# One transformer block on one core: the second attention's values divided with features on partitions

## The chip, the core and the metric

One Trainium2 chip; the kernel runs on one of its cores, with five engines: PE (TensorE, matmuls and transposes), DVE (VectorE), ACT (ScalarE), POOL (GpSimd) and SP, whose queue issues all transfers here. The metric is the device time of one execution in microseconds. Every number of this section and the next ones comes from the kernel before.

## The reference

For each of 16 batches x of 512 tokens by 128 features, in fp32 (`ln` is a layer norm without weights):

```
x = x + attn_a(ln(x))     # linear attention, 16 heads of 64: q = softmax over d, k = softmax over tokens,
                          #   context = q^T k, out = context v, then w_out, b_out
x = x + ffn(ln(x))        # r = sigmoid(xr W_r), k = xk W_k, out = r * (relu(k)^2 W_v);
                          #   xr, xk mix each token with the one before it (mu_r, mu_k)
x = x + attn_b(ln(x))     # 16 heads of 8, rotary embedding, softmax(q k^T / sqrt 8) v, then W_O
x = x + ffn(ln(x))        # the same ffn
```

## The kernel before

The block is a software pipeline over batches, written out by hand. A step i works on up to five batches at once, one stage each: batch a=i has its q and k of the first attention made (`proj_half`, `exp_half`, `context`), s=i-1 finishes that attention and runs the first FFN (f1), l=i-2 is projected for the second attention (h3, q, k, v), b=i-3 goes through scores, exponentials and weighted values, e=i-4 is divided by the softmax sums, multiplied by W_O and run through the second FFN (f2). Steps 0 to 2 fill, steps 16 to 19 drain (`draining(i)`, no batch a). Each step has 16 units n. In a unit of a full step PE runs three projection matmuls into bank 4, four score matmuls into banks 0 to 3 and four weighting matmuls of the unit before into bank 6 ("the fixed part" below), then whatever the step's plan hangs on that unit; ACT takes two exponentials. `places(i)` says in which unit some pieces stand (`v1`: the value product of f1). Other units stand in the code (`n == 12`). Each engine executes its own instructions strictly in the order written; `hold` makes it wait until a batch's signal has a count.

Values are weighted transposed: bank 6 gathers, per half u of the heads, 128 rows (16 for each of 8 heads) by 512 tokens. v32 holds 8 value columns for each head and a column of ones, so that one of the rows is the softmax sum. DVE copies the bank to U[u] (`pv_copy`), PE transposes it (`u_transposes`, four fp32 matmuls), DVE divides with tokens on partitions (`normalise`: reciprocal of 32 sums, product to c_tok), and after both halves PE transposes c_tok (`c_transposes`), ACT copies it to cT (`cT_copy`) and PE multiplies by W_O (`heads_out`, L1453). The first half is transposed at the end of unit 15, the second in unit 1, c_tok in unit 2, heads_out stands in unit 5. x2 of f1 leaves `end_ffn1`; the next step's `ln_norm(2, ...)` makes h3 (tile h) of it, which `h3_transposes` reads in unit 0.

Bank 4 is shared by the projections, k and r of both FFNs, and c_tok's transposes; bank 7 by the remaining transposes, the value products and the projection of batch l. In the drain DVE also does bank copies (L893) and mixing that ACT does in full steps.

Of the kernel before, what the change touches and what calls it, by code (L numbers as in the profile page):

```python
# [15 lines left out]
P = 128  # L16
# [20 lines left out]
def hybrid_block(nc, x, w_qkv, w_out, b_out, W_Q, W_K, W_V, W_O, W_r, W_k, W_v, mu_r, mu_k,  # L37
# [21 lines left out]
    with ExitStack() as ctx:  # L59
# [84 lines left out]
        cT = sb("cT", [P, N])  # L144
        w_sq = [[h[:, :] for h in kq_halves[2 * t:2 * t + 2]] for t in range(2)]
# [61 lines left out]
        for pre in ("b", "g"):  # L207
# [3 lines left out]
                ("s_mm", 16), ("s_exp", 16), ("pv", 16), ("pv_sb", 2), ("u_T", 2), ("u_norm", 4),  # L211
# [13 lines left out]
        def places(i):  # L225
# [5 lines left out]
            return Places(c1=8, T=2, M=3, Y=4, h1T=5, h3T=0, pb=3, hT1=7, k1=9, r1=10, kT=11, qT=12, v1=13, mid=5)  # L231
# [24 lines left out]
        def _(sp):  # L256
# [122 lines left out]
        def _(pool):  # L379
# [38 lines left out]
            def v_copy(z, j, p):  # L418
                pool.tensor_tensor(v32[p][:, :, :, 0:DB], qkv_sb[:, :, 2 * D:W3].rearrange("p c (h d) -> p c h d", h=HB),
# [27 lines left out]
            def clear_values():  # L447
# [3 lines left out]
                for t in range(2):  # L451
                    pool.memset(v32[t][:, :, :, DB:DB + 1], 1.0).then_inc(v0_ok.sem, 1)
# [118 lines left out]
        def _(act):  # L571
# [51 lines left out]
            def gates(f, j):  # L623

                hold(act, f["r"], j)
                act.activation(f["gate_sb"][:, :, :].rearrange("p c d -> p (c d)"), PS[:, 4, :], ACT.Tanh, scale=0.5)\  # L626
# [76 lines left out]
            def fused(i, p):  # L703
# [7 lines left out]
                for n in range(16):  # L711
# [6 lines left out]
                    if n == 2 and E:  # L718
                        cT_copy(z, e)
# [70 lines left out]
        def _(dve):  # L790
# [165 lines left out]
            def pv_copy(z, b, u):  # L956
                hold(dve, z["pv"], b, 8 * u + 8)
                hold(dve, z["u_T"], b, u - 1)
                dve.tensor_copy(U[u][:, :], PS[:, 6, :]).then_inc(z["pv_sb"].sem, 1)  # L959

            def normalise(z, b, u):
# [3 lines left out]
                dve.reciprocal(den_rcp[:, :, :], src[:, :, :, DB]).then_inc(z["u_norm"].sem, 1)  # L965
                hold(dve, z["u_norm"], b, 2 * u + 1)
                dve.tensor_tensor(c_tok[:, :, 64 * u:64 * u + 64].rearrange("p c (h d) -> p c h d", h=8),
                                  src[:, :, :, 0:DB], den_rcp[:, :, :].unsqueeze(3).to_broadcast([P, NC, 8, DB]),
                                  ALU.mult).then_inc(z["u_norm"].sem, 1)

# [86 lines left out]
            def fused(i, p):  # L1057
# [17 lines left out]
                if E:  # L1075
                    normalise(z, e, 1)
# [24 lines left out]
                if S:  # L1101
                    ln_norm(1, s, x1, hn1)
                if E and draining(i):
# [6 lines left out]
                if B:  # L1110
# [35 lines left out]
                if B:  # L1146
                    normalise(z, b, 0)
# [67 lines left out]
        def _(pe):  # L1215
# [134 lines left out]
            def ffn_r(f, j):  # L1350
                hold(pe, f["mix"], j)
                hold(pe, f["relu"], j)
                for c in range(NC):
                    mm = pe.matmul(PS[:, 4, c * D:(c + 1) * D], f["mixed"][0][:, c * P:(c + 1) * P], WrT,  # L1354
# [173 lines left out]
            def fused(i, p):  # L1528
# [7 lines left out]
                for n in range(16):  # L1536
                    if A:
# [4 lines left out]
                        if E and n == 3:  # L1542
                            hold(pe, z["ct_sb"], e)
# [8 lines left out]
                        if E and n == 13:  # L1552
                            hold(pe, f2["gate"], e)
# [15 lines left out]
                    if n == 0 and L and at.h3T == 0:  # L1569
                        hold(pe, z["u_norm"], e, 2)  # L1570
                        h3_transposes(l)
                    if n == 1 and E:
                        if L:
                            hold(pe, h3_sp, l)
                        else:
                            hold(pe, z["u_norm"], e, 2)
                        u_transposes(z, e, 1)
                    if n == 2 and E:
                        if A:
                            hold(pe, ph_exp, a, 3)  # L1580
                        else:
                            hold(pe, ph_exp, NB - 1)
# [250 lines left out]
```

## Time and profile before

| | us |
|---|---|
| runs, median (3 runs) | 1062.75 |
| lowest, highest | 1061.67, 1063.92 |
| the profiled execution | 1061.35 |
| its span in the trace | 1059.6 |
| PE busy | 970.6 (92%) |
| ACT busy | 773.4 (73%) |
| DVE busy | 630.9 (60%) |
| POOL busy | 422.1 (40%) |
| mean granted PE clock | 0.977 |

All times in the trace are from the span's start, which lies 1.75 us inside the profiled execution's own time. Busy time is the union of an engine's instructions; matmuls overlap, so the start of one to the start of the next tells more than their durations. "Idle before" names how long the engine had nothing in work ahead of an instruction and whose end let it go. Full steps repeat every 61.0 us; the step taken as a sample below begins with unit 0 at 470.01, and the units ahead of it belong to the step before.

### The profile page before, as it was taken

The page shows a single profiled execution, that of the slowest core. Times are in us where ns is not written, and L with a number is a line of the kernel's source. Part 1 is how long each engine was busy: PE and PEld are TensorE (multiplying, and loading weights), DVE is VectorE, ACT ScalarE, POOL GpSimd, SP SyncE. Part 2 cuts the span into 40 slices and gives each one's busy share as a digit, 9 for nine tenths or more (in the row PEclk, how much of TensorE's full clock was granted, in tenths as well). Part 3 has the DMA queues.
Part 4 walks back from the last instruction along what each step waited for, and adds up shares of the span by engine and source line. Part 5 has one row for each costly group of instructions (what it writes and reads, how often), then busy time and mean ns, then how long its engine had stood idle before and what let it go on. Part 6 is the DMA issues. An engine that isn't in the chain of part 4 may idle for free.

```text
span 1059.6 us, 21453 instructions
## 1 busy us (share of the span) xinstructions
PE 970.6 (92%) x8311; PEld 534.4 (50%) x8311; DVE 630.9 (60%) x1520; ACT 773.4 (73%) x895; POOL 422.1 (40%) x306
## 2 busy tenths in 40 slices
PE   5987989999999999999999999999999999898983
PEld 3775435455554545545454554545454554443332
DVE  5666536575565657565564756656465755675332
ACT  4655776878788787868778787877878787676870
POOL 4757252624434362534335262542526234223000
PEclk9998999999999999999999999999999999998995
DMA  5002212223131222323122222312222231322210
GB/s 171 26 13 92 59 60 66 75 61 100 50 97 44 72 64 63 96 56 96 40 71 71 66 85 60 101 31 81 66 66 70 61 91 44 97 57 84 70 41 15
DMA packets 61938, 72.25 MB, mean 68 GB/s; under 512 B 12289, under 2 KB 38786, under 8 KB 61826
## 3 DMA queue, kind: packets, MB, share of 16 engines
q1 hardware_dynamic: 61826, 70.75, 23.3%
q8 instruction: 71, 1.16, 0.5%
q14 instruction: 41, 0.34, 0.1%
HBM read 16.19 MB, written 20.97 MB: 35 GB/s over the span
## 4 chain that ended last, share of the span: by engine, by line
PE 67%; DVE 12%; ACT 12%; issue 5%; POOL 2%; SPq 1%; DMA 1%; ACTq 0%; DVEq 0%; POOLq 0%
PE PS L1437 17%; PE PS L1254 8%; PE PS L1393 7%; PE PS L1256 5%; PE PS L1255 5%; PE PS L1249 5%; PE PS L1310 4%; ACT work L585 4%; PE PS L1354 3%; PE PS L1361 3%; PE PS L1331 3%; PE PS L1348 2%; ACT hn L612 2%; ACT k_relu L621 1%; ACT gate L626 1%
## 5 line engine op out<-in xcount | busy, mean ns | idle before, releaser
L585 ACT ACTIVATE work<-PS 128x2048 f32<-128x2048 f32 x208 | 390.6, 1878 | 0.8 <-PE PS L1393 0.4
L1437 PE MATMUL PS<-work,v 128*32 128x512 f32 x2048 | 275.9, 611 | 6.4 <-DVE U L959 5.9
L579 ACT ACTIVATE work<-PS 128x512 f32<-128x512 f32 x256 | 152.0, 597 | 176.9 <-PE PS L1256 174.7
L384 POOL TENSOR_TENSOR rs<-ve,half_neg 128x4 f32<-128x4 f32 x64 | 65.3, 1020 | 367.8 <-DVE ve L806 367.8
L397 POOL TENSOR_TENSOR work<-work,q_rcp 128x1024 f32<-128x1024 f32 x64 | 121.9, 1904 | 146.7 <-DVE q_rcp L858 146.7
L1254 PE MATMUL PS<-wqk,h1h 128*128 128x512 f32 x256 | 121.8, 476 | 25.5 <-ACT gate L626 13.4
L1393 PE MATMUL PS<-q_st,k_st 32*128 32x512 f32 x832 | 106.1, 499 | 0.1
L1256 PE MATMUL PS<-wqk,h1l 128*128 128x512 f32 x256 | 102.3, 400 | 0.0
L1255 PE MATMUL PS<-wqk,h1h 128*128 128x512 f32 x256 | 101.8, 397 | 0.0
L1310 PEld LDWEIGHTS PS<-work 128*64 128x64 f32 x2048 | 65.4, 138 | 42.5 <-ACT work L579 33.9
L855 DVE TENSOR_REDUCE q_sum<-work 128x16 f32<-128x1024 f32 x64 | 77.7, 1213 | 12.4 <-ACT work L579 11.9
L1393 PEld LDWEIGHTS PS<-q_st,k_st 32*128 32x128 f32 x832 | 40.0, 183 | 77.0 <-issue 71.3
L1310 PE MATMUL PS<-work 128*64 128x64 f32 x2048 | 74.2, 226 | 3.0 <-POOL work L397 3.0
L1437 PEld LDWEIGHTS PS<-work,v 128*32 128x32 f32 x2048 | 40.5, 108 | 70.2 <-issue 62.4
L407 POOL TENSOR_TENSOR k_act<-k_relu 128x512 f32<-128x512 f32 x32 | 33.3, 1042 | 103.6 <-ACT k_relu L621 103.6
L1254 PEld LDWEIGHTS PS<-wqk,h1h 128*128 128x128 f32 x256 | 48.8, 191 | 46.9 <-ACT gate L626 18.7
L590 ACT ACTIVATE work<-PS 128x1024 f32<-128x1024 f32 x48 | 49.3, 1026 | 29.3 <-PE PS L1410 29.1
L928 DVE CAST k_hi<-PS 128x512 fp32r<-128x512 f32 x16 | 11.1, 692 | 88.1 <-PE PS L1249 88.1
L1256 PEld LDWEIGHTS PS<-wqk,h1l 128*128 128x128 f32 x256 | 48.8, 190 | 11.3
L874 DVE TENSOR_TENSOR x<-PS,xr 128x512 f32<-128x512 f32 x16 | 10.9, 683 | 68.1 <-PE PS L1337 68.1
L1255 PEld LDWEIGHTS PS<-wqk,h1h 128*128 128x128 f32 x256 | 49.4, 193 | 1.0
L592 ACT ACTIVATE work<-PS 128x1024 f32<-128x1024 f32 x48 | 49.2, 1024 | 0.0
(149 smaller groups left out, 1645.3 us busy)
## 6 DMA issues: line engine op xcount, KB each, us to landing
qkv_scratch<-qkv_sb SPq DMA_DIRECT2D x16, 768.0 KB, 3.6
k_st<-k_hi SPq DMA_DIRECT2D x128, 64.0 KB, 2.1
k_st<-k_lo SPq DMA_DIRECT2D x128, 64.0 KB, 2.1
q_st<-q_hi SPq DMA_DIRECT2D x128, 64.0 KB, 2.1
q_st<-q_lo SPq DMA_DIRECT2D x128, 64.0 KB, 2.1
xa<-in_attn_a_x SPq DMA_DIRECT2D x16, 256.0 KB, 3.0
xr<-in_attn_a_x SPq DMA_DIRECT2D x16, 256.0 KB, 2.9
x_scratch<-x SPq DMA_DIRECT2D x16, 256.0 KB, 2.0
```

Source lines behind the costliest of these rows:

```text
L384: pool.tensor_tensor(rs[:, :], ve[:, :], half_neg[:, :], ALU.pow).then_inc(rstd[n].sem, 1)
L397: pool.tensor_tensor(q3, q3, q_rcp[:, :].unsqueeze(2).to_broadcast([P, HA, DA]), ALU.mult)\
L579: act.activation((EQ, EK)[r // 2][c % 2][:, (r % 2) * 512:(r % 2) * 512 + 512], PS[:, bank, :], ACT.Exp)\
L585: act.activation(probs[n % 2], PS[:, 0:4, :], ACT.Exp).then_inc(z["s_exp"].sem, 1)
L855: dve.reduce_sum(q_sum[:, :], EQ[c % 2].rearrange("p (h d) -> p h d", h=HA), AX_X).then_inc(q_rc.sem, 1)
L1249: mm = pe.transpose(PS[:, bank, c * P:(c + 1) * P], src(c), ident[:, :])
L1254: pe.matmul(dst, w[0], h[0], start=True, stop=False)
L1255: pe.matmul(dst, w[0], h[1], start=False, stop=False)
L1256: return pe.matmul(dst, w[1], h[0], start=False, stop=stop)
L1310: mm = pe.matmul(PS[s * DA:s * DA + DA, 5, t * DA:t * DA + DA], EK[c % 2][:, cols], EQ[c % 2][:, cols], start=(c == 0 and t == 0), stop=(c ...
L1393: mm = pe.matmul(PS[:, h, :], k_st[g % 2][rows, kc * P:(kc + 1) * P], q_st[g % 2][rows, :], start=True, stop=True, tile_position=(32 * h, 0))
L1437: mm = pe.matmul(PS[32 * h:32 * h + 32, 6, :], v_flat[p][:, kc, at:at + 32], probs[n % 2][:, h, :], start=(n % 8 == 0), stop=(n % 8 == 7), ...
```

## The change

v32 gets values and ones in turn (even and odd columns), so that in U[u] every even row is a value and the odd row behind it the matching softmax sum. Two transfers on SP for each half take the even and the odd rows to `parted`, 64 partitions each: values and sums then lie on the same partitions, features in the order that the permuted W_O has. `divide` is a DVE reciprocal of 128x512 and a product, which writes cT. The transposes of U and c_tok, normalise and cT_copy are gone from the main path. r of f2 goes to bank 7 in unit 13 (before: bank 4, unit 12), the value product of f1 moves from unit 13 to 14 in steps 4 and later, that of f2 from 14 to 15. In draining steps the first half's bank copy comes ahead of the norm for f2.

```diff
+        parted = sb("parted", [P, 2, N])
...
-            return Places(c1=8, T=2, M=3, Y=4, h1T=5, h3T=0, pb=3, hT1=7, k1=9, r1=10, kT=11, qT=12, v1=13, mid=5)
+            return Places(c1=8, T=2, M=3, Y=4, h1T=5, h3T=0, pb=3, hT1=7, k1=9, r1=10, kT=11, qT=12, v1=14, mid=5)
...
+            def part_values(z, j, u):
+
+                if u == 0:
+                    hold(sp, z["ct_sb"], j - 1)
+                hold(sp, z["pv_sb"], j, u + 1)
+                for t in range(2):
+                    sp.dma_start(parted[64 * u:64 * u + 64, t, :], U[u][t:P:2, :]).then_inc(z["c_in"].sem, 16)
...
                     stack_k(z, b, 1)
                     stack_q(z, b, 1)
+                if there(e):
+                    part_values(z, e, 1)
+                if there(b):
                     stack_k(z, b, 2)
                     stack_q(z, b, 2)
...
                     stack_k(z, b, 3)
                     stack_q(z, b, 3)
+                    part_values(z, b, 0)
...
-                    if n == 2 and E:
-                        cT_copy(z, e)
...
-                    if n == 12 and E:
+                    if n == 13 and E:
                         hold(act, f2["x"], e - 1, 1)
-                        gates(f2, e)
+                        gates(f2, e, 7)
...
+            def divide(z, j):
+                hold(dve, z["c_in"], j)
+                dve.reciprocal(parted[:, 1, :], parted[:, 1, :]).then_inc(z["c_rcp"].sem, 1)
+                hold(dve, z["c_rcp"], j)
+                hold(dve, z["o_mm"], j - 1)
+                dve.tensor_tensor(cT[:, :], parted[:, 0, :], parted[:, 1, :], ALU.mult).then_inc(z["ct_sb"].sem, 1)
...
-                if E:
-                    normalise(z, e, 1)
...
                 if A:
                     hold(dve, ph_exp, a, 2)
                     q_sums(a, 0)
+                if E:
+                    divide(z, e)
...
+                if B and draining(i):
+                    pv_copy(z, b, 0)
                 if E and draining(i):
                     ln_norm(3, e, x3, hn2)
...
-                    if n == 12 and E:
-                        if A:
-                            hold(pe, ph_exp, a, 13)
-                        ffn_r(f2, e)
...
-                    if n == at.v1 and S:
+                    if n == 13 and E:
                         if L:
                             hold(pe, z["split"], l)
+                        ffn_r(f2, e, 7)
+                    if n == at.v1 and S:
+                        if E:
+                            hold(pe, f2["gate"], e)
+                        else:
+                            hold(pe, z["split"], l)
                         ffn_v(f1, s)
-                    if n == 14 and E:
+                    if n == 15 and E:
```

On PE, in a full step from the end of unit 12 on (the first five rows behind a product are the next unit's fixed part), this stood before: r of f2, q's transposes, unit 13, and the value product of f1 (k_act).

```order
L1354 MATMUL PS<-W7T,mixed_r 128x128 x4
L1249 MATMUL PS<-ident,qk_rot 128x128 x4
L1254 MATMUL PS<-wqk,h1h 128x512
L1255 MATMUL PS<-wqk,h1h 128x512
L1256 MATMUL PS<-wqk,h1l 128x512
L1393 MATMUL PS<-q_st,k_st 128x512 x4
L1437 MATMUL PS<-work,v_1 32x512 x4
L1361 MATMUL PS<-W7T,k_act 128x128 x4
```

Now, from the start of unit 13 on:

```order
L1276 MATMUL PS<-wqk,h1h 128x512
L1277 MATMUL PS<-wqk,h1h 128x512
L1278 MATMUL PS<-wqk,h1l 128x512
L1416 MATMUL PS<-q_st,k_st 128x512 x4
L1460 MATMUL PS<-work,v_1 32x512 x4
L1377 MATMUL PS<-W7T,mixed_r 128x128 x4
L1276 MATMUL PS<-wqk,h1h 128x512
L1277 MATMUL PS<-wqk,h1h 128x512
L1278 MATMUL PS<-wqk,h1l 128x512
L1416 MATMUL PS<-q_st,k_st 128x512 x4
L1460 MATMUL PS<-work,v_1 32x512 x4
L1384 MATMUL PS<-W7T,k_act 128x128 x4
```

r of f2 stands behind unit 13's fixed part and the value product of f1 one fixed part further back.

On DVE in the first draining step (16), from h3's split to the mixing, before (qkv_sb copies are batch l's bank copies, x<-PS,xr is add_x1, x<-PS,x_back is add_x3):

```order
L918 TENSOR_TENSOR h3l<-PS,h3h 128x512
L965 RECIPROCAL den_rcp<-PS 128x32
L967 TENSOR_TENSOR c_tok<-PS,den_rcp 128x4x64
L893 COPY qkv_sb<-PS 128x384 x2
L874 TENSOR_TENSOR x<-PS,xr 128x512
...
L893 COPY qkv_sb<-PS 128x384
L813 TENSOR_SCALAR hn<-x,mom,rs 128x128 x8
L959 COPY U<-PS 128x512
L887 TENSOR_SCALAR mixed_k<-PS,mu 128x512
```

Now:

```order
L930 TENSOR_TENSOR h3l<-PS,h3h 128x512
L905 COPY qkv_sb<-PS 128x384 x2
L988 RECIPROCAL parted<-parted 128x512
L991 TENSOR_TENSOR cT<-parted 128x512
L886 TENSOR_TENSOR x<-PS,xr 128x512
...
L905 COPY qkv_sb<-PS 128x384
L825 TENSOR_SCALAR hn<-x,mom,rs 128x128 x4
L974 COPY U<-PS 128x512
L825 TENSOR_SCALAR hn<-x,mom,rs 128x128 x4
L899 TENSOR_SCALAR mixed_k<-PS,mu 128x512
```

The division stands between two bank copies and add_x1, and the copy of bank 6 between the norms of the two FFNs.

## Rows read from the trace of the kernel before

**Rows 1.** Windows, one full step: PE, PEld, DVE, ACT, POOL busy; clock; DMA; GB/s.

```profile
440.00:501.00 61.00, 58.83 (x520) 32.31 (x518) 37.99 (x93) 47.85 (x53) 25.89 (x19) 1.00 0.25 70
```

**Rows 2.** Timeline of PE: start, us, engine, line, op, tiles, count, idle before.

```profile
459.75 0.50 PE L1254 MATMUL PS<-wqk,h1h 128*128 128x512 f32 x1 [0.31 <-ACT gate L626]
...
462.07 1.16 PE L1361 MATMUL PS<-W7T,k_act 128*128 128x128 f32 x8
...
469.60 0.66 PE L1249 MATMUL PS<-ident,U 128*128 128x128 f32 x4
470.01 0.47 PE L1254 MATMUL PS<-wqk,h1h 128*128 128x512 f32 x1
...
473.39 0.66 PE L1249 MATMUL PS<-ident,h 128*128 128x128 f32 x4
...
476.54 0.66 PE L1249 MATMUL PS<-ident,U 128*128 128x128 f32 x4 [0.37 <-DVE h3l L918]
...
498.67 0.66 PE L1249 MATMUL PS<-ident,hn 128*128 128x128 f32 x4
```

**Rows 3.** Timeline of DVE, the same stretch.

```profile
471.24 1.35 DVE L813 TENSOR_SCALAR h<-x,mom,rs 128x128 f32<-128x128 f32 x4
...
489.73 0.69 DVE L874 TENSOR_TENSOR x<-PS,xr 128x512 f32<-128x512 f32 x1 [5.22 <-PE PS L1337]
...
496.29 1.12 DVE L813 TENSOR_SCALAR hn<-x,mom,rs 128x128 f32<-128x128 f32 x4
```

**Rows 4.** Timeline of POOL, the same stretch.

```profile
468.14 1.91 POOL L397 TENSOR_TENSOR work<-work,q_rcp 128x1024 f32<-128x1024 f32 x1 [0.42 <-DVE q_rcp L858]
470.00 1.73 POOL L402 TENSOR_TENSOR xr<-xr,b_all 128x512 f32<-128x512 f32 x1
```

**Rows 5.** Timeline of SP's queue, and transfers: count, KB each, us to landing.

```profile
475.76 1.23 SPq L309 DMA_DIRECT2D q_st<-q_lo  x2
...
qkv_scratch<-qkv_sb SPq DMA_DIRECT2D x16, 768.0 KB, 3.6
k_st<-k_hi SPq DMA_DIRECT2D x128, 64.0 KB, 2.1
```

**Rows 6.** Lines of DVE, asked singly: ns min/median/max, first and last start.

```profile
L866 DVE RECIPROCAL z_rcp<-z_sum x16: 203/203/206, 39.2 to 900.3; 128x8 f32<-128x8 f32 x16
...
L858 DVE RECIPROCAL q_rcp<-q_sum x64: 253/253/254, 23.4 to 894.3; 128x16 f32<-128x16 f32 x64
...
L903 DVE SCALAR_TENSOR_TENSOR out_sb<-gated,x x16: 692/1880/1953, 224.7 to 1052.2; 128x512 f32<-128x512 f32 x16
```

**Rows 7.** Timeline of DVE in the drain.

```profile
913.56 0.69 DVE L874 TENSOR_TENSOR x<-PS,xr 128x512 f32<-128x512 f32 x1 [0.40 <-PE PS L1337]
...
919.48 6.58 DVE L813 TENSOR_SCALAR hn<-x,mom,rs 128x128 f32<-128x128 f32 x8
...
1030.46 0.69 DVE L959 COPY U<-PS 128x512 f32<-128x512 f32 x1 [0.78 <-PE PS L1437]
```

**Rows 8.** Timeline of PE in the drain.

```profile
972.71 1.94 PE L1437 MATMUL PS<-work,v 128*32 128x512 f32 x8 [3.61 <-DVE U L959]
...
1034.33 1.84 PE L1453 MATMUL PS<-W7T,cT 128*128 128x128 f32 x8 [0.78 <-ACT cT L635]
```

**Rows 9.** Timeline of ACT in the drain.

```profile
998.53 0.60 ACT L635 ACTIVATE cT<-PS 128x512 f32<-128x512 f32 x1
```

**Rows 10.** Timeline of PE in the filling and the first full step.

```profile
122.48 0.63 PE L1249 MATMUL PS<-ident,h 128*128 128x128 f32 x4 [2.21 <-DVE h L813]
...
168.23 0.63 PE L1249 MATMUL PS<-ident,h 128*128 128x128 f32 x4 [1.75 <-DVE h L813]
```

**Rows 11.** Windows, PE alone: stretch, busy, granted clock, DMA share, GB/s.

```profile
123.00:126.00 3.00, 3.00 (x11) 0.53 0.79 250
126.00:129.00 3.00, 3.00 (x22) 0.90 0.03 12
...
168.00:171.00 3.00, 2.75 (x19) 1.00 0.35 87
```

More of the change, by code:

```diff
@@ L621, in relu, with gates @@
                 act.activation(k_relu[:, :], PS[:, 4, :], ACT.Relu).then_inc(f["relu"].sem, 1)
-            def gates(f, j):
+            def gates(f, j, bank=4):
                 hold(act, f["r"], j)
-                act.activation(f["gate_sb"][:, :, :].rearrange("p c d -> p (c d)"), PS[:, 4, :], ACT.Tanh, scale=0.5)\
+                act.activation(f["gate_sb"][:, :, :].rearrange("p c d -> p (c d)"), PS[:, bank, :], ACT.Tanh, scale=0.5)\
                    .then_inc(f["gate"].sem, 1)
@@ L957, in pv_copy @@
                 hold(dve, z["pv"], b, 8 * u + 8)
-                hold(dve, z["u_T"], b, u - 1)
+                if z is att[0]:
+                    hold(dve, z["c_in"], b - 1)
+                else:
+                    hold(dve, z["u_T"], b, u - 1)
                 dve.tensor_copy(U[u][:, :], PS[:, 6, :]).then_inc(z["pv_sb"].sem, 1)
@@ L1109, in fused @@
                     q_sums(a, 2)
-                if B:
+                if B and not draining(i):
                     pv_copy(z, b, 0)
@@ L1551, in fused @@
                             hold(pe, f2["relu"], e)
-                        if E and n == 13:
-                            hold(pe, f2["gate"], e)
                         proj_half(a, p, n, not B)
@@ L1569, in fused @@
                     if n == 0 and L and at.h3T == 0:
-                        hold(pe, z["u_norm"], e, 2)
+                        hold(pe, f1["x"], s - 1, 1)
+                        hold(pe, f2["x"], e - 1, 1)
                         h3_transposes(l)
[L1572 to L1578, printed above, removed]
-                        if A:
-                            hold(pe, ph_exp, a, 3)
-                        else:
-                            hold(pe, ph_exp, NB - 1)
-                            hold(pe, f2["gate"], e - 1)
-                        c_transposes(z, e)
                     if n == 2 and S:
                         if E:
-                            hold(pe, z["u_norm"], e)
+                            hold(pe, h3_sp, l)
                         else:
@@ L1605, in fused @@
                             hold(pe, t_ev, s)
-                        elif n == at.pb:
-                            hold(pe, z["u_norm"], e)
                         proj_b(l, n - at.pb)
@@ L1617, in fused @@
                     if n == 6 and at_batch(i, NB + 2):
-                        hold(pe, z["ct_sb"], e)
+                        hold(pe, f2["gate"], e - 1)
                         norm_transposes()
@@ L1641, in fused @@
                         else:
-                            hold(pe, z["ct_sb"], e)
+                            hold(pe, ph_exp, NB - 1)
+                            hold(pe, f2["gate"], e - 1)
                         ffn_k(f1, s)
@@ L1649, in fused @@
                         else:
-                            hold(pe, z["u_norm"], e)
+                            hold(pe, f2["x"], e - 1, 1)
                         ffn_T(f2, 3, e)
@@ L1661, in fused @@
                         else:
-                            hold(pe, z["ct_sb"], e)
+                            hold(pe, f2["gate"], e - 1)
                         ffn_k(f2, e)
@@ L1689, in fused @@
                         context(a, 2)
-                    if n == 15 and B:
-                        if E:
-                            hold(pe, f2["x"], e, 1)
-                        elif S:
-                            hold(pe, f1["x"], s, 1)
-                        u_transposes(z, b, 0)
             def guarded_a(j, p):
```

27 lines of the change are left out of this document (12 added, 15 removed).

## The prediction

> **What bounds the kernel now.** I read the stage windows first, then the TensorE (PE) timeline of one step, then VectorE (DVE), GpSimd (POOL) and the DMA queue in the same stretch, and last the drain. The window of one step shows PE busy for 58.83 us of 61.00 and ACT for 47.85 [rows 1]: PE sets the pace, and every PE idle gap is time. In the step I use, unit 12 ends near 459.7 us and the next step begins at 470.01. The gaps that matter stand in the PE rows [rows 2]: 0.31 us on the second FFN's gate ahead of unit 13, 0.37 us on h3l ahead of a U transpose. There is none ahead of the h transposes at 473.39, and that is the point on which this case turns: they read h, which DVE had finished only at 472.59 (471.24 plus 1.35) [rows 3]. The slack there is 0.8 us.
>
> **What PE loses in work.** Twelve fp32 transposes a step go. A set of four costs what it moves the next start by: 469.60 to 470.01, 0.41 us; I take the same for the second U set and for the c_tok set [rows 2]. With the two gaps: 3 x 0.41 + 0.31 + 0.37 = 1.91 us a step. The gate gap goes because r of the second FFN no longer sits in bank 4, which the next projection needs; the h3l gap goes because what now waits for h3l is the w_out product, a unit later. If nothing else moved, 12 steady steps would give 23 us.
>
> **What the later value products cost.** x2 of a batch needs the first FFN's value product, and h3 needs x2. That product started at 462.07, in unit 13 [rows 2]; it now comes one unit later. A unit's fixed part is 462.07 - 459.75 = 2.32 us; less the vanished gap of 0.31 us, the product starts 2.01 us later. Behind it DVE works without a break: the gate product, x2, its statistics, a q sum, the other gate product, out_sb, h until 472.59, 10.52 us from product to h [rows 2, 3]. Taking normalise's two short instructions (between the bias add's start at 470.00 and h at 471.24) out of this chain gives nothing: out_sb takes 1.88 us in the median against 0.69 us at least, since POOL's q_hat ran from 468.14 to 470.05, and h, started at 471.24, was then held by POOL's bias add, 470.00 to 471.73: its four instructions took 1.35 us where hn's took 1.12 [rows 3, 4, 6]. POOL's two instructions are triggered from the same chain and move with it. So h is ready at 472.59 + 2.01 = 474.60. PE, with 0.31 and 0.41 us saved by then, would be there at 473.39 - 0.72 = 472.67. It waits 1.93 us, part of it already ahead of the context product, which needs q_hat.
>
> The Trainium skill ("SBUF — State Buffer", section "SBUF: two separate sides") has the DVE and GpSimd port pair as an exclusive lock, held for a whole instruction. By that rule the first h instruction after out_sb still meets the waiting bias add; the rows just read agree (1.88 against 0.69 us). Without the lock the chain would be about 1 us shorter, which is the case of the first rival.
>
> Steady step: -1.91 + 1.93 = +0.02 us. Unit 2 then follows unit 1 with nothing between them, where its scores wait for an exponential; that can add up to 0.2 us. I take +0.1 us, 12 times: **+1 us**, with ends of -12 (h a full 1.0 us earlier) and +4.
>
> **Transfers and division, steady.** SP issues in order. Before, its eight stacking transfers ended at 476.99 (475.76 plus 1.23 for two, so 0.6 us each) [rows 5]. They stand behind the store of out_sb, now 2.01 us later: 479.0. The two new transfers follow, to 480.3; a 64 KB stacking transfer lands 2.1 us from issue [rows 5], so the second of these (128 KB) lands at about 481.8. At least one such time, at most that of the 768 KB store, 3.6 us [rows 5]: 481.8 to 483.3. Reciprocal has two rows: 8 elements 203 ns, 16 elements 253 ns [rows 6], 6.25 ns an element, so 203 + 504 x 6.25 = 3.35 us for 512. Bounds: 0.69 us, as any 128x512 pass [rows 6], and 13 us, if 203 ns for 8 went on in proportion (25 ns each), which the second row contradicts; I hold 3.35 to be near since the slope is a measured one, and reckon with 4.4 as its top, the slope read a third too low. The product of two SBUF operands is 0.69 us, taken from the same row. cT is then ready near 485.9, and the next batch's statistics and h end about 490.1.
>
> Who waits for that: add_x1 started at 489.73 when PE had its product [rows 3], so DVE is 0.4 us late there. The next need on PE is hn at 498.67; hn was complete at 497.41 [rows 2, 3]. Slack 1.26 us: hidden. A transfer 1.5 us slower and a reciprocal at 4.4 us come to 0.4 + 1.5 + 1.05 = 2.95 us, and overdraw it by 1.7 us a step, and that is a rival.
>
> The Trainium skill ("VectorE: DVE Perf Modes", section "First, the fixed hardware budget") gives the reciprocal's divide operation a repeat count of 8; if that means 8 cycles of 0.96 GHz an element it would be an estimate of 4.3 us for 512. The rows (6.25 ns, 6 such cycles) speak against it; by the rule the steady step would still hide it.
>
> **Filling.** The first step with all parts had a PE wait of 1.75 us for h [rows 10] and one for h3l, and its chain does not change (v stays in unit 14 there). Three sets of transposes and the h3l wait go, POOL's rs holds h as before: **-1.4 us**.
>
> **Drain, step 16.** DVE's order changes twice. The reciprocal stands ahead of add_x1, which started at 913.56 straight behind a bank copy [rows 7]. With 3.35 + 0.69 us put in, less the 0.40 us that DVE had waited there for PE, add_x1 is 3.6 us later, and so are both statistics, POOL's rotation and hn (919.48, eight instructions in 6.58 us, held by POOL) [rows 7]. PE's heads product waits for x1 and cT. Then the bank copy, now ahead of the second half of hn, needs a weighting that PE reaches only after the first hn; the four hn instructions behind it (1.12 us where POOL is quiet [rows 3]) come ahead of the mixing that fed PE. So PE's FFN part starts 3.6 + 1.1 = **4.7 us** late. Bounds: 1.5 if the reciprocal is short, 7 if it is 4.4 us and PE's clock falls.
> Step 17: the reciprocal delays the heads product by 2.1 us, but the bank copy placed first ends a PE wait of 3.61 us ahead of 972.71 [rows 8] of which hn, still held by POOL, gives back only part; I take 0, from +2 to -3. Step 18: ACT's cT copy (0.60 us) [rows 9] and one set of transposes that it waited for go, **-1.1 us**.
>
> **Tail.** Before: the last bank copy ends at 1031.15, heads starts at 1034.33, 3.18 us [rows 7, 8]. After: second issue 0.65 us after the copy, 2.1 us to land, 3.35 reciprocal, 0.69 product, 0.15 to start: 6.94 us, so **+3.8 us** (+1 to +6). Nothing hides it.
>
> **Sum.** +1 - 1.4 + 4.7 + 0 - 1.1 + 3.8 = +7.0 us on the profiled execution's 1061.35 us (span 1059.6 and 1.75 us around it, which I leave as it is): 1068.4. That execution lies 1.4 us under the median of the runs; the change is added to the median: 1062.75 + 7.0 = 1069.8.
>
> **Rivals.**
> 1. Faster: the chain to h shortens. If h's instructions take the port ahead of POOL's bias add, or POOL's two instructions fall otherwise, h comes up to 1.0 us earlier (most of the 1.24 us from 470.00 to 471.24) and PE's wait shrinks by as much: 12 x 1.0 = 12 us less, 1058. It decides from 7.0 / 12 = 0.6 us a step on, where the steady gain outweighs filling, drain and tail. For it: the DVE time that normalise frees. Against: the bias add already waited when out_sb ended.
> 2. Slower: TensorE's clock. Behind an idle of 2.21 us at 122.48 the granted clock was 0.53 for 3 us and 0.90 for 3 more, nearly all of the first stretch at the level of 1.2 GHz [rows 10, 11]; the idle of 1.75 us at 168.23 was followed by no such stretch [rows 10, 11]. My new wait is 1.93 us, broken by one short product, between these. A fall gives 3 x 0.47 + 3 x 0.10 = 1.7 us less of full clock. In half of the steps that is +10 us: 1080; in all, +20: 1090.
> 3. Slower: transfers and reciprocal late together, 1.7 us a step above: +20 us, 1090.
> 4. No change: the drain's waits overlap more than I add up and the steady step gains 0.3 us: 1063.
>
> **Chances.** Forecast 0.48 (own range 1065 to 1074), clock 0.20, late division 0.06, no change 0.13, chain shorter 0.13. A measurement of this kernel can tell about 0.2%, 2.1 us. The forecast is slower nearly throughout; faster 0.14, same 0.17, slower 0.69. Range 1059 to 1084.
>
> **What would show it.** Right: an idle gap of about 1.5 us (2 with the one at the context product) on PE ahead of the h transposes in each steady step, released by DVE h; none on the second FFN's gate; a step still of 61.0 us; reciprocals of 3.3 us; heads product some 7 us after the last bank copy. Wrong: steps of 60 us or less (rival 1), windows behind the h transposes with granted clock under 1 (rival 2), PE waiting for hn or the next batch's h (rival 3), or a reciprocal of 0.7 us, which would take about 8 us of drain and tail away.

## The result, and the profile after

| | before | after |
|---|---|---|
| runs, median us | 1063.14 (4 runs) | 1078.47 (4 runs) |
| lowest, highest | 1061.67, 1063.92 | 1076.79, 1080.01 |
| ratio, 95% interval | | 1.0146, 1.0122 to 1.0169 |
| the profiled execution, its span | 1061.35, 1059.6 | 1076.79, 1075.0 |
| mean granted PE clock | 0.977 | 0.974 |

The change costs 15.3 us; I had forecast 7.0. A second set of five runs of the changed kernel (e13 below) gives 1.0155, 1.0133 to 1.0176. The profiled execution of after is the shortest of its nine.

The full steps went as forecast. PE's timeline around the sampled step boundary (columns as in rows 2):

```profile
458.17 1.16 PE L1377 MATMUL PS<-W7T,mixed_r 128*128 128x128 f32 x8
...
461.39 1.16 PE L1384 MATMUL PS<-W7T,k_act 128*128 128x128 f32 x8
...
469.50 1.15 PE L1332 MATMUL PS<-work 128*64 128x64 f32 x32 [0.32 <-POOL work L411]
472.04 0.63 PE L1271 MATMUL PS<-ident,h 128*128 128x128 f32 x4 [1.38 <-DVE h L825]
```

The gate gap of [rows 2] is gone, and in its place PE waits 0.32 us for q_hat and 1.38 us for h. DVE in the same stretch:

```profile
468.03 1.88 DVE L915 SCALAR_TENSOR_TENSOR out_sb<-gated,x 128x512 f32<-128x512 f32 x1
469.83 2.06 DVE L825 TENSOR_SCALAR h<-x,mom,rs 128x128 f32<-128x128 f32 x4
...
478.79 3.35 DVE L988 RECIPROCAL parted<-parted 128x512 f32<-128x512 f32 x1 [2.00 <-DMA parted<-U]
```

h starts as soon as out_sb is done, 1.80 us behind out_sb's start where it was 2.53 before (468.71 to 471.24), so normalise's absence does free 0.7 us of DVE. Then h takes 2.06 us where [rows 3] had 1.35, and those 0.7 us are gone again. The reciprocal is 3.35 us. The step as one window (columns as in rows 1), and the two stretches that answer to [rows 11]:

```profile
123.00:126.00 3.00, 2.84 (x20) 1.25 (x18) 2.84 (x13) 2.11 (x4) 1.01 (x1) 1.00 0.79 224
...
168.00:171.00 3.00, 2.84 (x21) 1.03 (x19) 2.90 (x6) 2.63 (x3) 0.00 (x0) 1.00 0.37 123
448.94:509.93 60.99, 57.64 (x506) 31.16 (x506) 40.14 (x91) 47.45 (x52) 25.83 (x19) 1.00 0.27 79
```

60.99 us again: PE works 1.2 us less and waits as much more, at full granted clock. The two short stretches ran at full clock too, and the first of them had not in [rows 11], although PE had waited 2.18 us for h just ahead of it, as before (2.21). In other executions with the same filling the clock did fall there (e6, e13), so that part of the filling's gain is not the change's doing. So the whole loss lies in the drain. I cut it at the heads products of steps 15 to 19, which both kernels have (PE windows: stretch, length, busy, clock, DMA, GB/s). Before:

```profile
858.23:915.44 57.21, 54.08 (x497) 1.00 0.24 68
915.44:961.00 45.56, 42.47 (x281) 0.93 0.29 82
961.00:1004.27 43.27, 37.74 (x246) 0.92 0.28 77
1004.27:1034.33 30.06, 25.15 (x177) 1.00 0.15 40
1034.33:1059.60 25.27, 8.73 (x30) 0.57 0.07 16
```

After:

```profile
855.96:915.99 60.03, 53.14 (x486) 1.00 0.25 73
915.99:969.60 53.61, 42.74 (x269) 0.90 0.27 79
969.60:1013.16 43.56, 35.76 (x234) 0.95 0.31 90
1013.16:1050.20 37.04, 25.88 (x160) 0.87 0.14 44
1050.20:1075.00 24.80, 8.96 (x30) 0.50 0.06 16
```

201.4 us have become 219.0, 17.7 more; the rest of the kernel is 2.3 us shorter. (In the profile of e13, the same kernel in its longest execution, the drain is 223.0 us: the second stretch 56.2, the third 45.0, the others within 0.2 us of these.) Length less busy time is PE's idle time: 33.2 us before, 52.6 after, 19.4 more. Busy time fell by only 1.7 us, although four batches' transposes are gone, since more of it ran at the lower clock (in the fourth stretch 0.87 where it was 1.00). PE in the drain:

```profile
915.99 1.70 PE L1476 MATMUL PS<-W7T,cT 128*128 128x128 f32 x8 [2.19 <-DVE x L886]
...
927.12 1.09 PE L1271 MATMUL PS<-ident,hn 128*128 128x128 f32 x4 [4.85 <-DVE hn L825]
...
955.47 0.63 PE L1271 MATMUL PS<-ident,h 128*128 128x128 f32 x4 [1.91 <-DVE h L825]
...
969.60 1.13 PE L1476 MATMUL PS<-W7T,cT 128*128 128x128 f32 x8 [2.16 <-DVE cT L991]
...
1013.16 2.04 PE L1476 MATMUL PS<-W7T,cT 128*128 128x128 f32 x8 [2.04 <-DVE cT L991]
...
1050.20 2.04 PE L1476 MATMUL PS<-W7T,cT 128*128 128x128 f32 x8 [8.67 <-DVE cT L991]
```

Every heads product stands behind a wait; before, only the last one did, 0.78 us [rows 8]. In exchange the wait of 3.61 us [rows 8] is gone. What DVE did meanwhile:

```profile
908.73 0.56 DVE L905 COPY qkv_sb<-PS 128x384 f32<-128x384 f32 x1 [6.74 <-PE PS L1278]
...
911.26 3.34 DVE L988 RECIPROCAL parted<-parted 128x512 f32<-128x512 f32 x1
...
915.25 0.68 DVE L886 TENSOR_TENSOR x<-PS,xr 128x512 f32<-128x512 f32 x1
...
921.36 5.62 DVE L825 TENSOR_SCALAR hn<-x,mom,rs 128x128 f32<-128x128 f32 x4
...
1008.93 3.35 DVE L988 RECIPROCAL parted<-parted 128x512 f32<-128x512 f32 x1 [8.06 <-DMA parted<-U]
...
1042.06 0.69 DVE L974 COPY U<-PS 128x512 f32<-128x512 f32 x1
1045.98 3.35 DVE L988 RECIPROCAL parted<-parted 128x512 f32<-128x512 f32 x1 [3.23 <-DMA parted<-U]
```

In step 16 DVE sat idle for 6.74 us and then divided ahead of add_x1. In step 18 it was idle for 8.06 us, but on a transfer. SP's queue shows why:

```profile
1000.04 0.39 SPq L324 DMA_DIRECT2D out<-out_sb  x1
...
1005.49 1.23 SPq L320 DMA_DIRECT2D parted<-U  x2
...
1042.78 1.10 SPq L320 DMA_DIRECT2D parted<-U  x2
```

U had been copied by 1000.9; the store of out_sb and eight stacking transfers (k_st and q_st, the scores' operands) stood ahead of its two.

### The profile page after: what moved, and what is told of

It reads as the page before. It is cut to its first block, busy times and chain, and to the rows that moved or that the text cites. A ratio compares the mean times of both kernels' runs of the same rounds, so it can differ in the third digit from the quotient of the medians.

```text
span 1075.0 us, 21043 instructions
## 1 busy us (share of the span) xinstructions
PE 952.6 (89%) x8119; PEld 516.4 (48%) x8119; DVE 668.7 (62%) x1488; ACT 764.5 (71%) x879; POOL 421.5 (39%) x306
## 4 chain that ended last, share of the span: by engine, by line
PE 59%; DVE 17%; ACT 13%; issue 6%; POOL 2%; SPq 1%; DMA 1%; DVEq 0%; ACTq 0%
PE PS L1460 16%; PE PS L1276 7%; ACT work L599 6%; PE PS L1416 6%; PE PS L1278 5%; PE PS L1277 5%; PE PS L1271 4%; PE PS L1377 3%; DVE h L825 3%; PE PS L1353 3%; DVE q_sum L867 2%; PE PS L1384 2%; PE PS L1370 2%; DVE gated L910 2%; PE PS L1332 2%
## 5 line engine op out<-in xcount | busy, mean ns | idle before, releaser
L988 DVE RECIPROCAL parted<-parted 128x512 f32<-128x512 f32 x16 | 53.6, 3348 | 42.5 <-DMA parted<-U 42.5
L604 ACT ACTIVATE work<-PS 128x1024 f32<-128x1024 f32 x48 | 49.3, 1026 | 42.3 <-PE PS L1433 42.3
L910 DVE SCALAR_TENSOR_TENSOR gated<-gate,PS 128x512 f32<-128x512 f32 x32 | 21.2, 664 | 78.6 <-PE PS L1384 78.6
```

The source lines that it names most:

```text
L988: dve.reciprocal(parted[:, 1, :], parted[:, 1, :]).then_inc(z["c_rcp"].sem, 1)
```

## The experiments

All are timed against the kernel before on the same chip; "ratio" is to it, with a 95% interval.

**Does the reciprocal's length reach the drain?** e1 leaves the reciprocal out and multiplies by 1.0 in its place:

```diff
-                dve.reciprocal(parted[:, 1, :], parted[:, 1, :]).then_inc(z["c_rcp"].sem, 1)
+                dve.tensor_scalar(parted[:, 1, :], parted[:, 1, :], 1.0, None, ALU.mult).then_inc(z["c_rcp"].sem, 1)
```

> The changed kernel, with the 128x512 reciprocal of the divisors replaced by a multiplication of the same 128x512 values by 1.0, so the output is values times divisors instead of the quotient; every wait and transfer stays. The reciprocal takes 3.35 us, such a pass 0.7 us at most, so 2.65 us less each time. Theory A (the reciprocal's length is what the drain and the tail pay for, in steps 16, 17, 18 and the last one): about 4 x 2.65 = 10 us less than the changed kernel's 1078.5, so 1067 to 1070, and some half-clock stretches behind the heads product gone; steady step unchanged at 61.0 us, because there the division is hidden. Theory B (the place of the division and its transfers in the queues is what costs, not its length; only the tail has the reciprocal on the path): 2.65 us less, 1076. Theory C (the division is not hidden in the steady steps either): another 0.4 us in each of 12 steps, 1063 or less.

1063.9 us, ratio 1.0008 (0.9999 to 1.0017), 14.6 less than after. The pass took 0.43 us, so each reciprocal lost 2.93 us, four of them 11.7. Theory A, and more than its sum: PE waits for no heads product in steps 16 to 18 any more, and the half clock behind it in step 18 went too. The steady step stayed at 61.0.

**Where did the steady gain go?** e2, the division alone (the gates and the holds, not shown, follow the products):

```diff
-            return Places(c1=8, T=2, M=3, Y=4, h1T=5, h3T=0, pb=3, hT1=7, k1=9, r1=10, kT=11, qT=12, v1=14, mid=5)
+            return Places(c1=8, T=2, M=3, Y=4, h1T=5, h3T=0, pb=3, hT1=7, k1=9, r1=10, kT=11, qT=12,
+                          v1=13 if early(i) else 14, mid=5)
+
+        def early(i):
+
+            return i >= 4
...
+                    if n == 12 and E and early(i):
+                        if A:
+                            hold(pe, ph_exp, a, 13)
+                        ffn_r(f2, e)
...
-                    if n == 13 and E:
+                    if n == 13 and E and not early(i):
...
-                    if n == 15 and E:
+                    if n == (14 if early(i) else 15) and E:
```

> The division with features on partitions alone: r of the second FFN goes back to bank 4 in unit 12, the first FFN's value product to unit 13, the second's to unit 14, in every step from step 4 on. Theory A (in the changed kernel the steady step saved 1.9 us of PE work and gave it back as a wait for h, because the products came a unit later): PE's wait of 1.38 us ahead of the h transposes and 0.32 us ahead of the context product go, the wait on the second gate (0.31 us) returns, the steady step is 59.5 us instead of 61.0, 12 x 1.45 = 17 us, and 1 to 2 us in step 17; 1078.5 - 18.5 = 1060 (1057 to 1063). Theory B (the step is held by something else, ScalarE's exponentials or the division that is then late for hn): the step stays at 60.5 to 61.0 us and the time at 1073 to 1078. Theory C (the gap comes back elsewhere, on the gate or ahead of unit 0): 1066 to 1072.

1058.2 us, ratio 0.9946 (0.9933 to 0.9960). The heads products are 59.6 us apart (before 60.95), 1.37 a step. Theory A. PE's rows there: the gate gap is back, and the h transposes wait for nothing.

```profile
453.74 0.50 PE L1281 MATMUL PS<-wqk,h1h 128*128 128x512 f32 x1 [0.31 <-ACT gate L645]
...
467.00 0.66 PE L1276 MATMUL PS<-ident,h 128*128 128x128 f32 x4
```

**What holds h?** e3:

```diff
-                if S:
+                if S and not (A and E):
                     add_bias(s)
                 if A:
                     q_hats(a, 0)
+                if A and E:
+                    add_bias(s)
```

> The changed kernel with one POOL instruction moved in the full steps: the bias add (1.72 us) stands behind the first q_hat of the next step instead of ahead of it, so it no longer runs while DVE wants to normalise h. Theory A (h's four instructions take 2.06 instead of 1.12 us only because of this instruction; h is what PE waits for): h is ready 0.9 us earlier, PE's wait ahead of the h transposes falls from 1.38 to about 0.5 us, 12 x 0.9 = 11 us less: 1067.5. Theory B (h is held by something else, or out_sb's 1.88 us is what counts, which POOL's q_hat sets): nothing, 1078. Theory C (the bias add then holds DVE or POOL at the start of the step, where q sums, q_hat and the reciprocal run): context or hn late, 1080 or more.

1069.8 us, ratio 1.0068 (1.0054 to 1.0082), 8.7 less than after. Theory A: h takes 1.10 us, PE waits 0.42 us for it, and most steps are 60.05 us.

```profile
467.10 1.88 DVE L917 SCALAR_TENSOR_TENSOR out_sb<-gated,x 128x512 f32<-128x512 f32 x1
468.90 1.10 DVE L827 TENSOR_SCALAR h<-x,mom,rs 128x128 f32<-128x128 f32 x4
```

**Is the loss in the drain alone?** e4: in every place that touches batch j the old path is taken for batches 12 to 15. From step 15 on, r and the value products stand in the units of the kernel before, and the drain's bank copy is behind hn again.

```diff
+        def old(j):
+            return j >= NB - 4 and there(j)
...
-                if E:
+                if E and not old(e):
                     divide(z, e)
...
+                if E and old(e):
+                    normalise(z, e, 1)
```

> The changed kernel in full steps up to 14; batches 12 to 15, whose division falls into the draining steps, go through the transposes and the token-wise division of the kernel before, with the value products and r in the units of the kernel before from step 15 on, and the bank copy behind hn again. Theory A (filling gains 2.4 us, the steady steps nothing, and the drain and the tail lose all of the rest): 1063.1 - 2.4 - 0.5 = 1060 (1058.5 to 1062). Theory B (part of the loss sits in the steady steps, hidden in my reading of one step): 1064 to 1072.

1060.6 us, ratio 0.9978 (0.9968 to 0.9988). Theory A: full steps 61.0 us, the drain's five stretches within 0.25 us of before's, so filling and the full steps bring 2.4 us.

**Length or place?** e5 moves `divide` ahead of the first projection copy in draining steps, e6 also moves the transfers ahead of the stacks:

```diff
+                if E and draining(i):
+                    divide(z, e)
                 if L and draining(i):
                     p_copy(l, 0)
...
+                if there(e) and draining(i):
+                    part_values(z, e, 1)
                 if there(b):
                     stack_k(z, b, 1)
                     stack_q(z, b, 1)
```

> The changed kernel; in the draining steps DVE divides ahead of the first two projection copies instead of behind them; the transfers stay behind the eight stacking transfers on SP. In the changed kernel DVE was idle for 6.74 us (step 16) and 5.27 us (step 17) ahead of the first projection copy, and the values had landed 3 us before it in step 16. Theory A (what the drain pays for is the place of the reciprocal, ahead of what PE waits for): in step 16 it runs from 906.3 to 909.7, the first projection copy comes 1.6 us late and add_x1 about 2.5 us early; in step 17 the values land at 962.9 behind the stacks, so the copies there are 4 us late; steps 16 and 17 together -1 to -3 us: 1075.5 to 1077.5. Theory B (order on DVE does not matter as long as 3.35 us must be spent): 1078.5. Theory C (the projections are then late on PE, and the clock falls once more): 1080 to 1083.

1074.7 us, ratio 1.0116 (1.0094 to 1.0137); the runs spread from 1070.8 to 1078.6. 3.7 us less than after, with overlapping intervals, and 0.8 us beyond theory A's range.

> As the run before, and in the draining steps the two transfers of the values go ahead of the eight stacking transfers on SP. Theory A (place and queue are the cause; the reciprocal is fully hidden in the idle time ahead of the first projection copy in steps 16 and 17 and ahead of heads in step 18, and only the tail keeps its 3.35 us): 3.6 us less in step 16, 2.2 in 17, 2.0 and its half-clock stretch of some 2 us in 18, less about 1 us for stacks that are late for unit 4: 1069 to 1072. Theory B (the reciprocal's length costs wherever it stands): 1076 to 1078. Theory C (the stacks, 1.2 to 2.4 us late, make PE wait at unit 4 in every draining step): 1073 to 1076.

1071.5 us, ratio 1.0082 (1.0066 to 1.0097). Theory A: the same reciprocals, 7.0 us less. All but the tail's now run in DVE's idle time, and hn in step 16 takes 3.14 us instead of 5.62. Part of what theory C feared is there as well: in step 18 the stacks are late, and PE waits 2.33 us for them ahead of a score (0.59 in after).

```profile
904.33 3.35 DVE L990 RECIPROCAL parted<-parted 128x512 f32<-128x512 f32 x1 [1.46 <-DMA parted<-U]
...
909.61 0.56 DVE L907 COPY qkv_sb<-PS 128x384 f32<-128x384 f32 x1 [1.20 <-PE PS L1282]
...
918.54 3.14 DVE L827 TENSOR_SCALAR hn<-x,mom,rs 128x128 f32<-128x128 f32 x4
...
998.16 3.35 DVE L990 RECIPROCAL parted<-parted 128x512 f32<-128x512 f32 x1 [3.38 <-DMA parted<-U]
...
1002.67 0.54 PE L1437 MATMUL PS<-q_st,k_st 32*128 32x512 f32 x4 [2.33 <-DMA q_st<-q_lo]
```

**The bank copy.** e7 has `pv_copy(z, b, 0)` of draining steps behind `ln_norm(3, ...)` again.

> The changed kernel with the bank copy of the draining steps back behind the second hn, as before. Theory A (as predicted: it costs 1.1 us in step 16 and gives back as much in step 17): 1078 +-1. Theory B (moving it forward cost more than it gave, since in step 17 PE waits for hn anyway): 1075 to 1077. Theory C (it gave what the 3.61 us wait of before promised): undone, 1080 to 1082.

1078.2 us, ratio 1.0148 (1.0129 to 1.0166). Theory A's total, with larger parts: between the heads products the undoing gives 1.3 us in step 16 and costs 3.0 in step 17, and 1.1 come back in step 18.

**Both causes out.** e8 is e2 with e4's treatment of batches 12 to 15.

> The two causes taken out together: the new division in all full steps up to batch 11, r and the value products in the units of the kernel before in every step, and batches 12 to 15 divided as before. Theory A (the costs are separate and add up: steady step 59.6 us as measured with the products early, filling 2.5 us ahead, drain and tail as before): 1063.1 - 2.5 - 11 x 1.38 = 1045.4 (1044 to 1047.5). Theory B (without the late products the drain's start meets the shorter steps, and part of the gain is given back, as the products-early run lost 9.4 us between the heads products of steps 16 and 17): 1048 to 1053.

1046.8 us, ratio 0.9851 (0.9830 to 0.9873). Theory A.

**The tail, and the later products in the drain.** e9 takes the old path for batch 15 alone, e10 puts r and the products early from step 15 on.

> The changed kernel in everything but batch 15, the last: its two value banks are transposed and divided by tokens as in the kernel before (r and the second value product of step 18 in the units of before for it). Theory A (the tail pays for the transfer, the landing, and the reciprocal with nothing beside them; from the last bank copy to the heads product 7.45 us against 3.18 before, and 0.5 us because the copy stands behind out_sb): 4.3 to 4.8 us less, 1073.9 (1073 to 1075). Theory B (the tail interval was 7.0 us longer than before, and all of it hangs on the last division): 1071.5. Theory C (PE is cold after the wait in either kernel and the time after the heads product grows): 1076 to 1078.

1076.6 us, ratio 1.0129 (1.0115 to 1.0144). The medians do not decide: this one is 1.9 us under after's and in theory C's range, with overlapping intervals. In the profiled executions the stretch between the last two heads products shrank from 37.04 to 32.25 us, 4.8, as theory A has it, all others being within 0.5 us; the runs differ in granted clock (0.969 to 0.976).

> The changed kernel with r and the value products in the units of before from step 15 on only; the division stays new everywhere. Theory A (the later products cost the drain as well: PE waits 1.91 us for h in step 17 and 1.38 in step 16, and each next bank copy is late): 3 to 5 us less, 1073.5 to 1075.5, as the drain of the run with the products early everywhere was 5.0 us shorter. Theory B (the reciprocal is what holds the drain, the h waits are absorbed): 1077 to 1078.5.

1071.4 us, ratio 1.0061 (1.0042 to 1.0081), 7 less than after, theory A and more. But the six runs lie between 1066.9 (granted clock 0.979) and 1075.9 (0.968): one program, 9 us apart. The profiled execution is the longest of them, and even there the stretch up to the last heads product is 34.4 us (37.0 in after): in step 18 PE waits 0.76 us for the division instead of 2.04, and no half clock follows. e2 has the same there, 0.78 and 34.4 us.

```profile
1014.08 1.13 PE L1481 MATMUL PS<-W7T,cT 128*128 128x128 f32 x8 [0.76 <-DVE cT L996]
```

**More of the new division, and the bias add.** e11 keeps the new division up to batch 14 as in e6, products early; e12 is e8 with e3's move.

> Products and r early in every step, the new division for batches 0 to 14, in draining steps ahead of the projection copies and with its transfers ahead of the stacks; batch 15 and the tail as before; bank copy behind hn. Against the version with batches 12 to 15 as before (1046.8) this keeps the new division in steps 16 to 18, hidden. Theory A (hidden, it saves each draining step its transposes): 1043 to 1046. Theory B (it is hidden but the drain has nothing to gain, since PE waits there for DVE): 1046 to 1048. Theory C (the stacks that come late for unit 4 or the projection copies cost): 1048 to 1052.

1051.2 us, ratio 0.9892 (0.9877 to 0.9907). Theory C: hidden or not, the new division has nothing to win in the drain; step 17 to 18 is 3.0 us longer than in e8, and in it PE waits 2.71 us for the late stacks.

> The version of 1046.8 us (new division up to batch 11, products early, batches 12 to 15 as before) with the bias add of the full steps behind the first q_hat. With the products early h is ready when PE comes to it. Theory A (a wait that is not there cannot be shortened): 1046.8 +-1, steady step 59.6. Theory B (out_sb and h run ahead and something behind them, statistics or q sums, comes earlier): 1042 to 1045. Theory C (the move costs where q_hat and the division run): 1049.

1045.7 us, ratio 0.9831 (0.9816 to 0.9845). The steady step is 59.6 us, as theory A says; the time is 0.1 us below its range, and not told apart from e8, whose interval overlaps.

**How much is the clock?** e13 is the changed kernel again, e14 keeps PE at work in its waits, e15 does so in e12:

```diff
+            def warm(count, bank):
+                for _ in range(count):
+                    pe.matmul(PS[:, bank, :], wqk_hi[:, 0:P], wqk_hi[:, 0:N], start=True, stop=True)
...
+                    if n == 5 and draining(i):
+                        bank4_free(i)
+                        warm(20 if i == FUSED - 1 else 4, 0 if i == FUSED - 1 else 4)
                     if n == 5 and E:
                         ...
                         heads_out(z, e)
```

> The changed kernel itself once more, beside the two runs below on one chip, since its profiled execution (1076.8 us, mean granted clock 0.974) was the shortest of four and the others ran at 0.965 to 0.974. Both theories: 1077 to 1080.

1079.5 us, ratio 1.0155 (1.0133 to 1.0176); 1077.1 to 1083.8.

> The changed kernel; in the draining steps and the tail PE multiplies constants into a PSUM bank that nobody reads while it would wait: 4 products (about 0.4 us each) ahead of the heads product in steps 16 to 18, 11 ahead of the first hn in step 16, 3 ahead of hn in step 17, and in the last step 20 ahead of heads, 11 ahead of hn and 5 ahead of k. Nothing else changes, and each group is a little shorter than the wait measured there. Theory A (the half-clock stretches of the drain follow from PE's waits, and cost the changed kernel what its idle time alone does not explain): granted clock 1.0 behind the heads products of steps 16 to 18 and in the tail, 10 to 13 us less: 1065 to 1069. Theory B (the half clock has another cause, or falls by chance): clock rows as before, 1077 to 1081, longer by what the groups overshoot. Theory C (the clock stays up for the drain and the steady-state cost is nil, but the work around keeps PE waiting at the same places): 1070 to 1075.

1071.8 us, ratio 1.0089 (1.0070 to 1.0108), 7.7 less than e13. The clock stayed up from 915 to 933 us and behind the heads products of steps 16 to 18, as theory A says; the time is not in its range but in theory C's. The clock still fell behind the waits for h (1.91 us) and hn (1.50 us) of step 17, where nothing was added or too little. My products took 0.25 us each and not 0.4, so 3.88 us of the tail's wait stayed open, and the clock fell there too:

```profile
918.00:921.00 3.00, 3.00 (x23) 1.00 0.17 22
...
927.00:930.00 3.00, 2.09 (x16) 1.00 0.45 136
...
1046.00:1049.00 3.00, 3.00 (x12) 0.50 0.01 3
...
1036.62 4.85 PE L1475 MATMUL PS<-wqk 128*128 128x512 f32 x20
1045.35 2.05 PE L1486 MATMUL PS<-W7T,cT 128*128 128x128 f32 x8 [3.88 <-DVE cT L991]
```

> The version of 1045.7 us (new division up to batch 11, products early, bias add later, batches 12 to 15 as before) with the same products of constants in its own waits: 4 ahead of hn in step 16, 7 in the wait for the bank copy of step 17 (3.61 us), and in the tail 1, 2 and 1 between the transposes, 11 ahead of hn and 5 ahead of k. Theory A: half clock behind 905 us, behind 957 us and in the tail goes, 3 + 2 + 4 us: 1036 to 1040. Theory B: nothing, 1045 to 1048.

1042.2 us, ratio 0.9806 (0.9788 to 0.9824), 3.5 less than e12: theory A's direction, less than its size. This is the fastest version I have: 20.7 us under the kernel before, 36 to 37 under the changed one.

## Why the prediction was wrong

The direction was right, and so was the mechanism of the full steps. The sum failed in the drain: of 15.3 us I had forecast 7.0. That 1078.5 still lies between my 1059 and 1084 is no merit, since I had filled the upper part of that range with half clock in the full steps, and there was none. Below each term is measured as how far the changed kernel has fallen behind since the heads product of step 15.

- **Steady, forecast +1; filling, -1.4: together 1.9 us too high.** They brought 2.3 us (the profiles) or 2.4 (e4). In the profiles the eleven steps between heads products give +0.2 us and the filling -2.5, and the latter is not firm: in the ten executions that have the changed kernel's filling the first heads product comes between 185.0 and 188.4 us: 185.0 to 186.2 where the clock stayed up behind the wait at 122 us, 186.0 to 188.4 where it fell. Before, in one execution in which it fell, it was 187.8. The h wait was 1.38 + 0.32 us against 1.93 forecast. e2 shows the 1.37 us a step that the division is worth, e3 that the h wait is the product's lateness plus 0.9 us of POOL's bias add. The Trainium skill ("SBUF — State Buffer", section "SBUF: two separate sides") has the port pair of DVE and POOL as an exclusive lock; e3 agrees (2.06 us against 1.10 once that instruction stands elsewhere).
- **Rival 1, chain shorter: false.** The 0.7 us that normalise freed went into h's longer time beside POOL's bias add.
- **Rival 2, the clock: false where I put it, true where I did not.** The full step ran at 1.00. In after's drain waits of 2.04 to 4.85 us stood ahead of half-clock stretches. e14 against e13: 7.7 us (7.0 by the ratios). e15 against e12: 3.5 us of this kind (2.7 by the ratios) are in the old drain as well. The difference, some 4 us, is my estimate of what the change pays for the clock, with the tail's part not fully taken out.
- **Rivals 3 and 4: false.** No full step waited for hn or the next batch's h. The drain's waits overlapped less than I had added up, not more.
- **Drain, step 16, forecast +4.7: measured +7.5** (unit 0 of step 17). add_x1 came 4.0 us late, as forecast (3.6), and the bank copy's 1.1 us is near the 1.3 of e7. What failed is "and hn (... held by POOL)": I let hn shift without changing. It had got 6.58 us for eight instructions [rows 7]; now four alone took 5.62 us, because the last projection copy waited 0.3 us for PE, hn started only 0.29 us ahead of POOL's rotation and met all three of its instructions. In e6, started 0.67 us ahead of it, the same four took 3.14, and so it went in every execution with these four: 0.67 us ahead in e1, e3, e5, e6 and e14, 3.13 to 3.19 us; 0.16 to 0.32 ahead in after, e2, e9, e10 and e13, 5.5 to 5.7. Lateness changed which POOL instructions ran beside them, for another 2.5 us.
- **Step 17, forecast 0 (+2 to -3): measured +1.6.** In the range I gave; the heads product waited 2.16 us (2.1 forecast, for which I had given no sum). The 1.91 us wait for h is the later product again, which I had counted only in full steps.
- **Step 18, forecast -1.1: measured +4.3. This is the step that failed most, by 5.4 us.** I counted the cT copy and a set of transposes that go, and took the division there as free, since DVE had nothing to do. But the values passed SP's queue behind the store and eight stacks, 4.6 us after U was there, and behind the landing and 4.04 us of arithmetic PE waited 2.04 us and then ran at half clock (weightings of 1.93 instead of 1.06 us). I had worked out just this queue for the full step, and not for the drain. e6 takes the queue away: heads waits no more, though PE then waits 2.33 us for the stacks. The queue is not the only cause. Its head, the store of out_sb, waits for the second FFN's value product, which the same change puts a unit later; with the products early in the drain (e10, e2) the queue is as long and heads waits 0.76 us, so 1.3 of the 2.04 us come from the later product, a term that I had at nothing in the drain.
- **Tail, forecast +3.8: measured +4.3** to the end, +4.7 up to the heads product. Copy to heads is 7.45 us against 3.18 (forecast 6.94); 0.5 us more because the last copy now stands behind out_sb.

7.5 + 1.6 + 4.3 + 4.3 = 17.7; less 2.3 is 15.4 us, the difference of the spans. Of the reciprocal I had the length right, 3.35 us. (My estimate of 4.3 us, from the Trainium skill's "VectorE: DVE Perf Modes", section "First, the fixed hardware budget", is too long here.) What I had wrong is what it costs where it stands. A short pass in its place takes off 14.6 us (e1), another place for it and its transfers 7.0 (e6), the earlier products in the drain 7.1 (e10), work for PE in its waits 7.7 (e14). These parts overlap, since each removes waits that the others need, and they must not be added.

What stays open: how the drain's loss divides between the reciprocal's place, the queue, the later products and the clock, since a run that takes one out changes the others too; e9's 4.8 us is read from one execution and not told apart by the medians; and why one program's drain keeps a granted clock of 0.979 in one execution and 0.968 in the next (e10) no run here shows.

## What to carry to other kernels

A unit of work that is hidden in the full steps has to be priced again in every step of the drain, each queue it passes included: there its cover is gone, a wait of 2.0 to 2.2 us is more often followed by half clock than not (here in 28 of 46), and the lateness moves DVE's instructions beside other POOL instructions. Before moving work off the bounding engine, ask what is late when the engine arrives sooner: here 1.4 us a step were real (e2), and were handed back by a product placed one unit later in the same change. A path that pays in the full steps need not be taken in the last ones: the mixed version (e8) is 1.5% faster than before, where both parts together were 1.5% slower.

## What the runs showed of the hardware

- A DVE reciprocal of 128x512 fp32 takes 3.35 us, as extrapolated from 8 and 16 elements; multiplying the same tile by a constant in place takes 0.43 us (e1).
- Four DVE instructions of 1.10 us in all took 3.14 us when they started 0.67 us ahead of three POOL products (e6), and 5.62 us when 0.29 us ahead (after); five executions each way agree.
- A wait's length alone does not tell whether half clock follows. Of the 46 PE waits of 2.0 to 2.2 us in the 17 profiles (after their first 100 us), 28 were followed by half clock within 5 us and 18 were not. The 2.16 us wait for the heads product of step 17 was in after and was not in e13, the same program. The 1.91 us wait for h in step 17 was in e1, e5, e6, e7 and e14 and was not in after, e3, e9 and e13. In e3 a wait of 1.38 us was, with one of 1.23 us 2.5 us ahead of it; the same pair in after was not. Every wait of 2.5 us and more was. PE products of constants in the waits kept the granted clock up in the drain (mean 0.984 against 0.968) and gave 7.7 us; an F32R product of 128x512 at full clock took 0.25 us.
- Versions with the new drain can spread more from one execution to the next: 1066.9 to 1075.9 us in six runs (e10), 1070.8 to 1078.6 in six (e5), against 1061.0 to 1066.0 for the kernel before over 54 runs.
